# Output set to x by DRAM transfers early on, products added to it by GpSimd's accumulating transfers, combination chunks in three of four steps

**Trace summary.** The page is one execution under the profiler, slowest core; times in us unless marked ns, Lnnn a source line. Parts: engine busy times, 40 slices in busy tenths (PEclk is TensorE's granted clock), DMA queues, the critical chain, the costliest instruction groups (busy, mean ns, idle before and its releaser), DMA issues.

```text
span 613.1 us, 10368 instructions
## 1 busy us (share of the span) xinstructions
PE 550.0 (90%) x3302; PEld 475.3 (78%) x3302; DVE 450.6 (73%) x1045; ACT 240.7 (39%) x506; POOL 232.5 (38%) x172
## 2 busy tenths in 40 slices
PE   1989999979978999999999999999997978789945
PEld 1757899759857999898999898998886757678744
DVE  6777768998767567566567566468999799778984
ACT  1473553437352432523432523444343523243120
POOL 6133323248873232222232232223556653511430
PEclk9989999989999999999999999999998999879987
DMA  9525432113326677676567677543356545421220
GB/s 310 191 76 176 159 130 72 49 47 106 108 96 198 197 190 219 177 216 198 170 183 226 177 199 213 149 128 91 60 121 140 108 111 113 110 58 23 55 57 19
DMA packets 110442, 83.18 MB, mean 136 GB/s; under 512 B 42292, under 2 KB 108724, under 8 KB 110388
## 3 DMA queue, kind: packets, MB, share of 16 engines
q1 hardware_dynamic: 98628, 69.01, 38.2%
q0 software_dynamic: 6144, 8.39, 6.9%
q10 hardware_dynamic: 5616, 5.11, 2.4%
HBM read 59.41 MB, written 23.07 MB: 135 GB/s over the span
## 4 chain that ended last, share of the span: by engine, by line
PE 60%; DVE 17%; issue 6%; DMA 6%; ACT 6%; POOL 4%; SPq 1%; DVEq 0%; ACTq 0%
PE psV L946 12%; PE psM L996 11%; PE psS L921 8%; PE psM L1005 5%; PE psM L973 5%; DMA xnT<-ys_dram,slot 4%; PE psM L896 4%; PE psM L932 3%; DVE O L764 3%; PE psM L901 3%; PE psM L968 3%; DVE PTs L744 3%; PE psM L954 3%; DVE Sx L712 2%; ACT qBD L490 2%
## 5 line engine op out<-in xcount | busy, mean ns | idle before, releaser
L946 PE MATMUL psV<-VB,PTs 128*128 128x132 f32 x1024 | 135.3, 285 | 23.9 <-DVE O L764 23.9
L440 POOL TENSOR_TENSOR Sx<-Sx,mx 128x752 f32<-128x752 f32 x64 | 94.9, 1483 | 154.3 <-DVE mx L722 154.1
L946 PEld LDWEIGHTS psV<-VB,PTs 128*128 128x128 f32 x1024 | 129.6, 196 | 29.3 <-issue 28.2
L434 POOL TENSOR_TENSOR Sx<-Sx,cst 128x752 f32<-128x752 f32 x28 | 46.9, 1677 | 182.5 <-DVE Sx L712 182.5
L921 PE MATMUL psS<-kBD,qBD 128*128 128x188 f32 x512 | 99.3, 326 | 0.2 <-DVE Sx L712 0.2
L921 PEld LDWEIGHTS psS<-kBD,qBD 128*128 128x128 f32 x512 | 85.9, 192 | 9.4 <-issue 2.6
L744 DVE STREAM_TRANSPOSE PTs<-Sx 128x512 f32<-128x512 f32 x128 | 82.8, 685 | 4.2 <-ACT Sx L501 4.2
L712 DVE TENSOR_TENSOR Sx<-psS,cst 128x752 f32<-128x752 f32 x64 | 60.0, 938 | 30.3 <-PE psS L921 29.9
L996 PE MATMUL psM<-xT,EB 128*128 128x128 f32 x624 | 76.5, 276 | 1.6 <-DMA EB<-in_L_ffn_up_w 1.6
L764 DVE TENSOR_TENSOR O<-psV,rs 32x128 f32<-32x128 f32 x256 | 73.5, 287 | 4.8
L996 PEld LDWEIGHTS psM<-xT,EB 128*128 128x128 f32 x624 | 73.8, 192 | 4.0 <-issue 1.9
(11 more groups left out here) (106 smaller groups left out, 671.8 us busy)
## 6 DMA issues: line engine op xcount, KB each, us to landing
EB<-in_L_ffn_gate_w SPq DMA_DIRECT2D x39, 256.0 KB, 3.0
EB<-in_L_ffn_up_w SPq DMA_DIRECT2D x39, 256.0 KB, 3.6
EB<-in_L_ffn_down_w SPq DMA_DIRECT2D x39, 256.0 KB, 3.1
VB<-v_dram SPq DMA_DIRECT2D x256, 32.0 KB
stage<-xs_dram SPq DMA_DIRECT2D x39, 128.0 KB, 2.2
ys_dram<-yb ACTq DMA_DIRECT2D x39, 128.0 KB, 3.2
xs_dram<-blank SPq DMA_DIRECT2D x9, 512.0 KB, 3.1
v_dram<-vS SPq DMA_DIRECT2D x8, 512.0 KB, 3.0
```

The costliest lines, as they stand in the source:

```text
L440: nc.gpsimd.tensor_tensor(s, s, mx[n % 3][:, :].unsqueeze(2).broadcast_to([P, 2 * G, KW]), ALU.subtract).then_inc(a_sub, 1)
L946: last = mm(psV[:, j, at:at + HS * VW], PTs[n % 2][:, k, j, i, :], VB[n % 2][:, i, k, :, VW * j:VW * j + VW], start=k == 0, stop=k == 1)
```

**Old kernel.**

| what | value |
|---|---|
| median of 3 runs | 616.04 us (613.49 to 616.31) |
| the profiled execution: its own time, its span | 614.93 us, 613.1 us |
| mean granted TensorE clock | 0.973 |
| busy over the span: TensorE, VectorE, ScalarE, GpSimd | 550.0, 450.6, 240.7, 232.5 us |
| transfers: bytes, mean rate | 83.18 MB, 136 GB/s |
| store of a chunk (256 KB), issue to landing, median | 2.1 us |
| load of x for a chunk (256 KB), issue to landing, median | 2.7 us |
| gather of a tile's expert rows, issue to landing, median | 3.9 us |
| zero fill of 512 KB in DRAM, issue to landing, median | 3.1 us |

**Reference program.**

```python
def reference(x, qkv_w, proj_w, proj_b, router_w, gate_w, up_w, down_w, shared_gate_w, shared_up_w, shared_down_w):
    xn = _layernorm(x, axis=-1)
    # attention: softmax over a band of keys, weighted by distance, then out @ proj_w.T + proj_b
    s = _L0_attn_ref(xn, qkv_w, proj_w, proj_b)
    # x -> sigmoid(max logit) * x -> silu(xe @ gate_w[e]) * (xe @ up_w[e]) @ down_w[e], for the expert e of each token
    # plus the shared expert: silu(x @ shared_gate_w) * (x @ shared_up_w) @ shared_down_w
    g = _silu(_L0_ffn_ref(xn, router_w, gate_w, up_w, down_w, shared_gate_w, shared_up_w, shared_down_w))
    return x + s * g
```

**Modification.** Eight transfers of 512 KB, one in each of the steps 8 to 15, copy x to the output in DRAM. After the multiplication by the attention's result, GpSimd issues an accumulating transfer that adds the product of a chunk to the output rows. The loads of x, VectorE's addition and the stores go away. Chunk c is no longer finished in the step of its number but of 4c/3, rounded down, after step 41 or 42; the last two chunks keep their steps. In steps (SiLU, result), chunks 0 to 13 were at 41 to 54 and 42 to 54 with the last at 58; they are now at 41 to 58 and 42 to 59.

```diff
 def silu_at(n):
-    return [c for c in range(NC) if max(C_STEP + 1 + c, 2 * BT * (c // 2) + 5 + c % 2) == n]
+    return [c for c in range(NC) if max(C_STEP + 1 + c * 4 // 3, 2 * BT * (c // 2) + 5 + c % 2) == n]
 def result_at(n):
-    return [c for c in range(NC) if max(C_STEP + 2 + c, 4 * c + 6) == n]
+    return [c for c in range(NC) if max(C_STEP + 2 + c * 4 // 3, 4 * c + 6) == n]
...
# SyncE's queue
-            def load_x(c):
-                b = c % 3
-                if c == 0:
-                    full(sp, ("xc", NX - 1))
-                if c >= 3:
-                    sp.wait_ge(d_st[b], 16 * (c // 3))
-                sp.dma_start(XR[b].rearrange("p (t c) -> p t c", t=CT), x_tiles[:, c * CT:(c + 1) * CT, :]).then_inc(d_x[b], 16)
-
-            def store(c):
-                b = c % 3
-                sp.wait_ge(d_o, c + 1)
-                sp.dma_start(out_v[:, c * CT:(c + 1) * CT, :], XR[b].rearrange("p (t c) -> p t c", t=CT)).then_inc(d_st[b], 16)
+            def preset(k):
+                rows = slice(k * NTOK // 8, (k + 1) * NTOK // 8)
+                sp.dma_start(out[rows, :], x[rows, :]).then_inc(d_pre, 16)
...
-                for c in result_at(n - 1):
-                    store(c)
-                    if c + 3 < NC:
-                        load_x(c + 3)
+                if ROUTE <= n < ROUTE + 8:
+                    preset(n - ROUTE)
...
-            for c in result_at(LAST):
-                store(c)
+            sp.wait_ge(d_pre, 16 * 8)
...
# GpSimd
+            def add_out(c):
+                pool.wait_ge(d_g, c + 1)
+                if c == 0:
+                    pool.wait_ge(d_pre, 16 * 8)
+                t = CT * c
+                pool.dma_start(out_v[:, t:t + CT, :], S0[:, t:t + CT, :] if t < EARLY else X[:, t:t + CT, :],
+                               accum_op=ALU.add).then_inc(d_st[c % 3], 16)
...
                 for c in silu_at(n + 1):
                     gather(c)
+                for c in result_at(n - 1):
+                    add_out(c)
+            for c in result_at(LAST):
+                add_out(c)
...
# VectorE, result(c)
                 stt(s, shared_rows(t).rearrange("p t c -> p (t c)"), 0.5, s, ALU.mult, ALU.mult).then_inc(d_g, 1)
-                dve.wait_ge(d_x[b], 16 * (c // 3 + 1))
-                dve.wait_ge(d_g, c + 1)
-                tt(XR[b], s, XR[b], ALU.add).then_inc(d_o, 1)
```

More of the change, by code:

```diff
@@ L218, in build @@
         Y = [EB[:, i * CT * C:(i + 1) * CT * C] for i in range(3)]
-        XR = [EB[:, (3 + i) * CT * C:(4 + i) * CT * C] for i in range(3)]
         ident = cst[:, C_ID:C_ID + P]
@@ L253, in build @@
         b_xT, b_et, b_ea, b_hT, b_y = (sem("b_" + n) for n in ("xT", "et", "ea", "hT", "y"))
-        d_y, d_x, d_st = ([sem(f"d_{n}{i}") for i in range(3)] for n in ("y", "x", "st"))
-        d_t, d_w, d_g, d_o = (sem("d_" + n) for n in ("t", "w", "g", "o"))
+        d_y, d_st = ([sem(f"d_{n}{i}") for i in range(3)] for n in ("y", "st"))
+        d_t, d_w, d_g, d_pre = (sem("d_" + n) for n in ("t", "w", "g", "pre"))
         x_tiles = x.rearrange("(t p) c -> p t c", p=P)
@@ L399, in _ @@
                     spread_v(n - 1)
-                if n == C_STEP:
-                    for c in range(3):
-                        load_x(c)
-            for c in result_at(LAST):
-                store(c)
+            sp.wait_ge(d_pre, 16 * 8)
             for b in range(3):
@@ L799, in result @@
             def result(c):
-                b, t = c % 3, CT * c
+                t = CT * c
                 s = (S0[:, t:t + CT, :] if t < EARLY else X[:, t:t + CT, :]).rearrange("p t c -> p (t c)")
```

**Estimate beforehand.** VectorE was taken to set the pace until 507 us, TensorE to be full from 541 to 567 us. 8 - 0.5 - 2.7 - 0.3 = 4.5 us gained, called 5 with less throttling: 611.0 us, range 603.5 to 619.

**Outcome.** Faster: a run takes 2.5% less time than it did.

| kernel | median | lowest to highest | ratio to before, 95% interval |
|---|---|---|---|
| before, in the runs beside it | 615.71 us | 613.49 to 616.31 | |
| changed | 599.38 us | 598.86 to 600.95 | 0.9745 (0.9715 to 0.9776) |

The change takes 16.3 us off, 2.5%. The profiled execution of the changed kernel took 600.95 us, its span is 599.1 us, the mean granted TensorE clock 0.976 (0.973 before).

The account below looks back on a forecast made before the run.

Parts of the forecast that it names:

- the spreading: Chunk steps from 443 us on: spreading takes back 2 us of gather waits, moves about 3 us of VectorE work after 541 us.
- half microsecond for less throttling: Whole kernel: half a microsecond that may come on top of the 4.5 us gained, from less throttling.
- The stretch before 507 us: From 443 to 507 us VectorE sets the pace, busy for 57.4 of 63.5 us, TensorE for 53.7.
- VectorE's additions: About 13 additions of x before 541 us, 0.69 us each, removed: 9 us off VectorE; 8 us gained with the spreading.
- GpSimd's issues: 16 added issues make a chunk step hold 6.7 us of GpSimd in 6 to 7 us: 0.5 us lost.
- The end: After the last multiplication, issue plus accumulating transfer take 5.5 to 6.5 us instead of 3.2 us: 2.7 us lost.
- The copies of x: Eight copies of 512 KB beside the spreads of v, in a stretch with room: 0.3 us lost.
- strongest other side: Chunk steps: GpSimd delays subtraction and gather, VectorE and ScalarE wait, the 8 us vanish: 620 us; slower was given 0.15.

**Why the prediction had the direction and a third of the size.**

The change made the kernel 16.3 us faster (615.71 to 599.38 us), and the forecast was 5 us (611.0, at best 603.5). The main cause of the measured gain is the one that the forecast took for a side effect: the new steps in which the chunks are combined. Alone, without any other part of the change, they took the kernel from 615.84 to 602.87 us, 13.0 us. The rest of the change alone gave 4.1 us (611.71 us). So the direction came out right for the smaller of two reasons.

**The order of the chunks: the step that failed.** The forecast gave the spreading 2 us of gather waits won back and 3 us lost to VectorE work moved behind 541 us, so by its terms the new steps alone cost 1 us; they gave 13.0. The failed term is the 2 us: with the new steps alone the steps 41 to 54 took 95.9 us instead of 110.7, 14.8 us less, while the steps 55 to 62 took 2.6 us more, about what the forecast had for the moved work. (The 14.8 us hold the waits and also the work that left the stretch; the forecast had booked that work as a loss behind 541 us, but not as a gain where it left.) It had seen that TensorE and VectorE idled over 6 us between 507 and 541 us, and that chunks 12 and 13 gather as soon as their rows are computed, but counted only a third of that idle time as gain. Moving just these two chunks one step later took the kernel from 615.21 to 607.28 us, 7.9 us: steps 53 and 54 fell from 19.4 to 12.1 us together, and the granted TensorE clock, 0.63 to 0.71 between 531 and 546 us in the kernel before, stayed at 1.00 there. The forecast's half microsecond for less throttling was too small as well: twelve matmuls on the chain of waits behind 541 us took 4.05 us where as many of the same kinds took 2.37 us at a clock of 1.00, an estimate of 1.7 us.

**The stretch before 507 us was read as an average.** VectorE was busy for 57.4 of 63.5 us, and the forecast took that as a stretch without pauses. But the 6 us that it idled lay mostly in one place: step 48 took 11.4 us where its neighbours took about 7. ScalarE stood 5.9 us in front of a gather; the copies of the next queries and keys, and the tanh of the shared expert, were written behind that wait, and VectorE stopped 3.5 us for the tanh. The changed kernel has no SiLU in step 48, which took 6.5 us. With as many chunks per stretch but one of them in step 48 and one in step 56, both took 10.6 us and the kernel 608.32 us instead of 599.38. So it isn't the number of chunks per stretch but which steps they avoid: the kernel before with one single step left free, 48, which also pushes chunks 12 and 13 back, took 603.89 us, 11.3 us less than the 615.21 us beside it. As chunks 12 and 13 alone gave 7.9 us, 3.4 us are left for step 48; it was not freed by itself.

**VectorE's additions: right.** The forecast saw VectorE setting the pace and took 9 us of its 11 us of additions as load off the stretch. With the new steps in both, the kernel with loads, additions and plain stores took 602.87 us and the one that stores the bare product took 591.02 us: 11.9 us for the additions, their waits and the loads, in the profiles 11.1 us between steps 41 and 63 and 0.9 us at the end.

**GpSimd's issues: too small.** The forecast took 0.5 us of loss from 1.6 us for an issue. The median issue took 1.90 us. Against the kernel that stores the bare product by SyncE the steps 41 to 63 took 3.5 us longer (143.1 against 139.6 us). Of that, 1.2 us lie in step 60, in front of which TensorE's clock had fallen to 0.65 in the changed kernel and stood at 1.00 in the other, and about 2.3 us are left. In step 54 the way is seen: the issue held the next subtraction back by 0.9 us, the gather behind it was issued 1.0 us later, and VectorE waited 0.82 us for the tanh of its rows.

**The end: too small.** The forecast had 2.7 us, taking the landing of an accumulating transfer of 256 KB to be little longer than the 3.9 us of a gather of one tile. The accumulating transfers landed a median of 5.3 us after the issue, up to 6.2, and from the last multiplication to the end it took 8.8 us where it had taken 4.0: 4.8 us lost. The plain store of the same rows landed in a median of 2.4 us; whether the accumulation or GpSimd's queue makes the difference, no run separates. By the Trainium skill, "DMA: Bandwidth & Descriptors", section "Anatomy of one DMA — SWDGE (gpsimd) path", a transfer issued by GpSimd takes about 2.0 us plus its bytes divided by 436,000, an estimate of 2.6 us for 256 KB. The accumulating ones measured here took about twice that, and the measurement decides.

**The copies of x: right, no cost is seen.** The forecast gave them 0.3 us. They were issued between 100.4 and 159.3 us, earlier than the 140 to 200 us given for these steps ahead of the forecast. Step 16, the first behind them, began at 165.8 to 166.4 us in three kernels with copies and at 166.0 to 167.1 us in five without, and step 41 at 430.0 to 431.3 us and at 429.4 to 431.7 us; 0.3 us can't be told within this scatter.

Going from kernel to kernel: 13.0 us from the steps (615.84 to 602.87 us), 11.9 us from the additions and loads (to 591.02 us), less 8.4 us for the accumulating transfers and the copies (to 599.38 us), is 16.5 us. So with the new steps in place, the transfers in the additions' stead were worth 3.5 us in all. The forecast's own sum, 8 less 3.5 and a half microsecond for the clock, had its gain too small by more than its costs. The strongest other side that it named, GpSimd delaying subtraction and gather until nothing was left, showed only as the 2.3 us above.

What stays open: how the 7.9 us of chunks 12 and 13 divide exactly between the waits themselves and the fallen clock, why the clock fell in front of step 60 in the changed kernel, and whether the 2.3 us inside the steps are all the issues' time or partly slower gathers beside the accumulating transfers.

**What to carry to other kernels.**

Where every engine runs in program order, list the length of each pipeline step before pricing a change: an average of 90% busy can hide one step of 11.4 us among steps of 7. A wait for a transfer belongs in a step in which nothing urgent is written behind it, and its issue at least one step after the data that it needs. Here shifting seven chunks by one step did both and was worth 11.3 us, as much as taking 11 us of arithmetic off VectorE; 7.9 us came with the second alone. An accumulating transfer issued by GpSimd is no free addition: it takes GpSimd's time for each issue, and here it landed 5.3 us after it where the plain store took 2.4 us. Behind the last piece of work of a kernel all of that is paid, here 4.8 us; an ordinary addition and store for the last chunk alone was not tried.

**What the runs showed of the hardware.**

- An accumulating transfer of 256 KB from SBUF to DRAM, issued by GpSimd, occupied GpSimd for 1.21 to 1.92 us and landed 4.3 to 6.2 us after the issue; the plain store of the same rows from SyncE's queue landed in 2.1 to 3.6 us, median 2.4 us. No run separates the accumulation from the queue.
- Eight DRAM-to-DRAM copies of 512 KB, landing a median of 3.9 us after the issue, ran between 100 and 165 us beside the spreading of the values and the scatter; the step behind them began no later than without them (165.8 to 166.4 us, against 166.0 to 167.1 us).
- In the kernel before TensorE paused 3.0 us, up to 532.1 us, and 2.3 us, up to 541.9 us, and the granted clock was 0.63 to 0.71 from 531 to 546 us and 0.97 in the 8 us behind. With chunks 12 and 13 moved, a pause of 1.7 us left it at 1.00. In the changed kernel it was 0.65 (554 to 558 us) behind a pause of 1.9 us, and in the kernel with the plain store 1.00 behind one of 1.7 us at the same place in the pipeline.
